# Graph attention with eight heads on one core: inputs and weights prepared per head or in quarters, and finer semaphores

## The chip, the cores and the metric

The kernel runs on one core of a Trainium2 chip. The metric is the device time of one execution in microseconds (us). A core has five engines with queues of their own: PE (matmul), ACT, DVE and POOL (elementwise work) and SP, which here only issues DMAs. They synchronise through semaphores. Matmuls write PSUM, which has eight banks of 128 x 512 float32 here.

## The reference

x is 2048 x 256, adj is 2048 x 2048 with about 0.8% nonzero entries, Wq, Wk and Wv are 256 x 2048 and Wout is 2048 x 256, all float32.

```
h = jnp.maximum(_layernorm(x, axis=-1), 0.0)
q = (h @ Wq).reshape(8, 2048, 256)          # k and v likewise
a = jnp.einsum('hnd,hmd->hnm', q, k) * 256 ** (-0.5)
a = a + adj + adj
mask = adj == 0.0
a = jnp.where(mask, -1000000.0, a)
a = jax.nn.softmax(a, axis=-1)
a = jnp.where(mask, 0.0, a)
out = jnp.einsum('hnm,hmd->hnd', a, v).transpose(1, 0, 2).reshape(2048, 2048)
y = x + out @ Wout
```

The reshape takes rows and not columns: head h is made of the 256 rows 256h to 256h+255 of x, each of which gives eight rows of q, k and v of that head. So head h needs only those 256 rows of the normalised x. The block of Wout for head h is its 256 rows 256h to 256h+255.

## The kernel before

Every float32 operand of a large matmul is split into two float16 parts, `hi` and `lo` (hi is the value rounded, lo is what is left), and a product is three matmuls: hi x hi, hi x lo, lo x hi. Weights are first scaled by a power of two, found from their largest absolute value.

**Ahead of the heads.** SP loads x (four DMAs), Wq, Wk, Wout and Wv, each in one DMA of 2 MB, into buffers that are used for something else later (`stage`: vw, a, bias, p_raw). DVE computes the row statistics of all of x (line 575), normalises it (595), finds the maximum of each weight along the row (`w_max`, line 584); POOL reduces it over the partitions (253), DVE makes the scale (`scale_of`), ACT writes the hi part of the whole 128 x 4096 weight (`w_part`, 432) and DVE the lo part (`split_w`, 609). PE transposes all of x (311). Wout's two parts go out to DRAM and come back one head at a time (260, 287). POOL multiplies the residual x in `y` by the output scale (257), and DVE divides it out at the very end (754).

**A head** is 16 row tiles of 128 rows (t = 0 to 15, u = t mod 2). PE projects q and k (`project_qk_pair`, 96 matmuls each for cp = 0 to 3), then V and its product with Wout (`project_v`, which alternates "V" and "F" units in the order `VF`). Each unit is one PSUM bank of four (`work`); ACT writes its hi part and DVE its lo part (`unit`), which frees the bank. For each tile PE makes the scores (24 matmuls of 512 columns, `scores`, lines 377 to 379) and two tiles later the product with V (`apply`, 16 matmuls of 512 columns and 16 of 256, interleaved, lines 387 and 389). Between the two stand, for tile t:

- DVE `softmax_shift` (717 to 725): adds the bias to the scores, takes the row maximum, and makes the shift of the exponent. Its two halves free two banks each.
- ACT `exp` (460, 463), then ACT `split_p` (471): the hi part of p, into the one buffer `p_hi`.
- The lo part of p: DVE `split_p` (733), or in head 0 POOL `lo_part` (272).
- DVE, still in `split_p`: the denominator (735) and its reciprocal (738).
- SP: one DMA transpose of p_hi (209) and one of p_lo (214) into pT.
- DVE `update_y` (747, 750): adds the product into y.

Both transposes of a tile raise one semaphore, `p_turned[u]`; ACT's next hi part and PE's `apply` wait for the two together:

```
act.wait_ge(p_turned[1 - u], 32 * (T // 2 * h + i + u))
act.activation(p_hi, a[:, u, :], ACT.Copy).then_inc(p_hi_ready, 1)
```

The order on each engine is the order of the code. In a tile of a loop of heads 1 to 7, DVE does `split_p(t + 1)`, then `softmax_shift(t + 2)`, then `update_y(t)`; ACT does `exp`, the load of a later bias, `split_p`.

**The bias.** In head 0 the bias of each tile is made from adj: SP loads it into `raw` (one buffer, `load_raw`, line 221), DVE makes a mask (667), ACT scales and reorders it (449), DVE puts the mask in (675), POOL stores it to `bias_dram` (267). Heads 1 to 7 load it from there (475). ACT does `bias_tile(t + 1)` right behind `exp(t)`, and DVE does `mask_tile(t + 2)`, `split_p(t + 1)`, `bias_tile(t + 2)`, `softmax_shift(t + 2)`.

## Time and profile before

| what | value |
|---|---|
| median of 3 runs (lowest to highest) | 1839.45 us (1836.14 to 1839.54) |
| span of the profiled execution, first to last instruction | 1838.0 us |
| the profiled execution's own time beside its span | not given apart; the median is 1.45 us above the span |
| PE busy | 1709.7 us (93%), 10272 matmuls |
| DVE, ACT, POOL busy | 1103.1 us (60%), 775.9 us (42%), 102.2 us (6%) |
| chain that ended last, by engine | PE 67%, issue 16%, DVE 7%, ACT 5%, DMA 2%, POOL 1% |
| mean granted TensorE clock | 0.984 of full |

A busy share is time in which an instruction of that engine was under way, over the span. "Issue" is time in which an engine waited for nothing that the profile shows. A timeline row gives the start of an instruction, its duration, engine, line, operation, what it writes and reads, and in brackets the idle time before it and what ended it.

### The profile page before, as it was taken

To read this page: it belongs to the slowest core of one execution; us is meant where nothing else is said; L and a number is where in the kernel's file an instruction comes from. 1 tells how busy PE (TensorE), PEld (TensorE's weight loads), DVE (VectorE), ACT (ScalarE), POOL (GpSimd) and SP (SyncE) were. 2 spreads that over 40 slices of the span, in tenths; PEclk is the share of its full clock that TensorE was granted. 3 is DMA by queue.
4 is the path that set the end of the run, shared out by engine and by line. 5 is a ranking of instruction groups with operands and counts; after the bars stand their busy time and mean duration, and the time that the engine had idled before them with its cause. 6 is when DMAs were issued, how large, how long until landed. Compare 5 with 4: busy or idle time off the path is not lost.

```text
span 1838.0 us, 29993 instructions
## 1 busy us (share of the span) xinstructions
PE 1709.7 (93%) x10272; PEld 1007.2 (55%) x10272; DVE 1103.1 (60%) x1839; ACT 775.9 (42%) x799; POOL 102.2 (6%) x69
## 2 busy tenths in 40 slices
PE   1768888899999999999999999999999999999996
PEld 1554444665557555764557555675557655575553
DVE  7856676356565566556565566655565566555664
ACT  2446666243444434433434434434433434433442
POOL 0213333100000000000000000000000000000000
PEclk9889999999999999999999999999999999999999
DMA  7138888348882688538883588727784488836884
GB/s 274 60 103 232 240 240 237 89 128 198 205 195 57 165 193 197 136 84 196 205 196 78 143 195 194 181 51 185 203 198 99 120 196 196 203 67 149 220 213 104
DMA packets 561860, 304.40 MB, mean 166 GB/s; under 512 B 535344, under 2 KB 541488, under 8 KB 542512
## 3 DMA queue, kind: packets, MB, share of 16 engines
q1 hardware_dynamic: 541856, 163.61, 43.7%
q10 hardware_dynamic: 16128, 117.45, 18.3%
q0 software_dynamic: 3856, 23.07, 3.4%
q8 instruction: 13, 0.21, 0.0%
q14 instruction: 7, 0.06, 0.0%
HBM read 148.90 MB, written 20.97 MB: 92 GB/s over the span
## 4 chain that ended last, share of the span: by engine, by line
PE 67%; issue 16%; DVE 7%; ACT 5%; DMA 2%; POOL 1%; ACTq 0%; DVEq 0%; SPq 0%; POOLq 0%
PE yps L387 18%; PE work L377 9%; PE yps L389 9%; PE work L379 9%; PE work L378 9%; PE work L322 4%; PE work L324 4%; PE work L323 3%; ACT p_raw L471 3%; PE work L335 1%; DMA pT<-p_raw 1%; PE work L337 1%; PE work L336 1%; DVE a L717 1%; DVE p_raw L733 1%
## 5 line engine op out<-in xcount | busy, mean ns | idle before, releaser
L387 PE MATMUL yps<-vw,pT 128*128 128x512 f16 x2048 | 684.8, 384 | 39.7 <-DMA pT<-p_raw 39.6
L389 PE MATMUL yps<-vw,pT 128*128 128x256 f16 x2048 | 564.2, 275 | 0.0
L460 ACT ACTIVATE a<-a,shift,kappa 128x2048 f32<-128x2048 f32 x128 | 268.0, 2094 | 672.8 <-DVE shift L725 672.8
L733 DVE TENSOR_TENSOR p_raw<-a,p_raw 128x2048 f16<-128x2048 f32 x112 | 256.7, 2292 | 369.3 <-ACT p_raw L471 369.3
L377 PE MATMUL work<-kT,qT 128*128 128x512 f16 x1024 | 390.4, 381 | 17.6 <-DVE kT L631 7.6
L378 PE MATMUL work<-kT,qT 128*128 128x512 f16 x1024 | 389.6, 380 | 0.0
L379 PE MATMUL work<-kT,qT 128*128 128x512 f16 x1024 | 389.4, 380 | 0.0
L387 PEld LDWEIGHTS yps<-vw,pT 128*128 128x128 f16 x2048 | 202.4, 99 | 291.7 <-issue 40.6
L717 DVE CUSTOM_DVE_ANT_0 a<-work,bias 128x1024 f32<-128x1024 f32 x256 | 304.4, 1222 | 70.0 <-PE work L379 40.0
L471 ACT ACTIVATE p_raw<-a 128x2048 f16<-128x2048 f32 x128 | 244.5, 1910 | 64.5 <-DMA pT<-p_raw 50.0
L389 PEld LDWEIGHTS yps<-vw,pT 128*128 128x128 f16 x2048 | 202.3, 99 | 35.7
L377 PEld LDWEIGHTS work<-kT,qT 128*128 (+1 forms) x1024 | 100.2, 98 | 155.9 <-issue 38.3
L379 PEld LDWEIGHTS work<-kT,qT 128*128 (+1 forms) x1024 | 100.5, 98 | 121.7 <-issue 1.6
L378 PEld LDWEIGHTS work<-kT,qT 128*128 (+1 forms) x1024 | 100.5, 98 | 107.6 <-issue 1.1
L747 DVE SCALAR_TENSOR_TENSOR y<-yps,rdenom,y 128x256 f32 (+1 forms) x128 | 61.9, 483 | 81.8 <-PE yps L389 76.0
L456 ACT ACTIVATE vT<-work 128x512 f16<-128x512 f32 x64 | 37.1, 594 | 106.8 <-PE work L324 106.8
L335 PE MATMUL work<-wo,vT 128*128 128x256 f16 x256 | 70.7, 276 | 11.7 <-DVE vw L633 11.7
L322 PE MATMUL work<-xT_hi,wv_hi 128*128 (+1 forms) x256 | 70.7, 276 | 6.4 <-DVE half_max L717 6.1
L322 PE MATMUL work<-xT_hi,wq_hi 128*128 (+1 forms) x256 | 71.8, 281 | 5.0 <-DVE qT L631 3.2
L272 POOL TENSOR_TENSOR p_raw<-a,p_raw 128x2048 f16<-128x2048 f32 x16 | 65.5, 4092 | 147.0 <-ACT p_raw L471 147.0
L323 PE MATMUL work<-xT_lo,wq_hi 128*128 (+1 forms) x256 | 71.8, 280 | 0.0
L324 PE MATMUL work<-xT_hi,wq_lo 128*128 (+1 forms) x256 | 71.7, 280 | 0.0
(96 smaller groups left out, 1624.6 us busy)
## 6 DMA issues: line engine op xcount, KB each, us to landing
bias<-bias_dram ACTq DMA_DIRECT2D x112, 1024.0 KB, 4.9
p_raw<-in_adj_dram SPq DMA_DIRECT2D x16, 1024.0 KB, 5.0
bias_dram<-bias POOLq DMA_DIRECT2D x16, 1024.0 KB, 4.7
pT<-p_raw SPq DMA_TRANSPOSE x256, 4.5
kT<-in_x_dram SPq DMA_DIRECT2D x4, 512.0 KB, 6.1
vw<-in_L_gnn_Wq_dram SPq DMA_DIRECT2D x1, 2048.0 KB, 13.2
a<-in_L_gnn_Wk_dram SPq DMA_DIRECT2D x1, 2048.0 KB, 17.7
p_raw<-in_L_gnn_Wout_dram SPq DMA_DIRECT2D x1, 2048.0 KB, 23.0
```

Of the source, the lines that this page charges most:

```text
L322: pe.matmul(o, hi, xT_hi[:, k, ds(x0, R)], start=(k == 0), stop=False)
L323: pe.matmul(o, hi, xT_lo[:, k, ds(x0, R)], start=False, stop=False)
L324: last = pe.matmul(o, lo, xT_hi[:, k, ds(x0, R)], start=False, stop=(k == KC - 1))
L377: pe.matmul(work[:, b, :], hi, kT[:, 0, k, cols], start=(k == 0), stop=False)
L378: pe.matmul(work[:, b, :], hi, kT[:, 1, k, cols], start=False, stop=False)
L379: last = pe.matmul(work[:, b, :], lo, kT[:, 0, k, cols], start=False, stop=(k == KC - 1))
L387: pe.matmul(yps[:, u, :], pT[:, u, 0, m, :], vw[:, m, :, :].rearrange("p s d -> p (s d)"), start=(m == 0), stop=False)
L389: last = pe.matmul(yps[:, u, D:2 * D], pT[:, u, 1, m, :], vw[:, m, 0, :], start=False, stop=(m == T - 1))
L460: act.activation(a[:, u, :], a[:, u, :], ACT.Exp, bias=shift[:, u:u + 1], scale=kappa[:, 0:1], accum_out=row_sum[:, u:u + 1])
L471: act.activation(p_hi, a[:, u, :], ACT.Copy).then_inc(p_hi_ready, 1)
L717: dve.tensor_tensor_reduce(a[:, u, cols], work[:, 2 * half:2 * half + 2, :].rearrange("p b n -> p (b n)"), bias[:, u, cols], 1.0, MASKED, ...
L733: dve.tensor_tensor(p_lo, a[:, u, :], p_hi, ALU.subtract).then_inc(p_split, 1)
```

## The change

1. **x** is no longer prepared whole. SP loads 256 rows; DVE and POOL (`row_scales`, which takes the inverse root by a power and two Newton steps) normalise them. For head 0 PE transposes them; for each later head the 256 rows are loaded by POOL, normalised and split while the head before runs, and turned by one DMA transpose on SP (`turn_x`), for which PE waits ahead of the next head's projections.
2. **Weights** Wq, Wk and Wv are loaded and split in quarters. The scale comes from the sum of squares (ACT Square with its accumulator), summed over the partitions by a matmul with ones; PE can project from one quarter while the next is being split.
3. **Wout** is loaded, scaled and split 256 rows per head (`wo_square`, `sum_wo`, `wo_scale`, `wo_high`, `wo_low`), never stored. Its scale differs by head, so DVE multiplies the reciprocal of the denominator by it (`rden`, `rdenom`); POOL's scaling of y and DVE's last division are gone.
4. **Bias**: `raw` has two buffers and is loaded from ACT's queue. Head 0 stores the bias of the even tiles only. Head 1 makes the odd ones once more from adj, and stores them; POOL also makes the lo part of p in head 1.
5. **Semaphores**: p_hi and p_lo have semaphores of their own (`hi_turned`, `lo_turned`). `apply` runs its 16 hi matmuls, then waits for lo, then runs its 16 lo matmuls.
6. The loop over a head's tiles is cut into several loops with the preparation of the next head between them; heads 0, 1 and 7 are written out, heads 2 to 6 are a loop.

```diff
...
             def turn_hi(made, applied, u):
...
-                sp.dma_start_transpose(pT[:, u, 0, :, :], p_hi).then_inc(p_turned[u], 16)
+                sp.dma_start_transpose(pT[:, u, 0, :, :], p_hi).then_inc(hi_turned[u], 16)
...
-                sp.dma_start_transpose(pT[:, u, 1, :, :], p_lo).then_inc(p_turned[u], 16)
...
+                sp.dma_start_transpose(pT[:, u, 1, :, :], p_lo).then_inc(lo_turned[u], 16)
...
+            def turn_x(g):
+
+                sp.wait_ge(x_split, g)
+                sp.sem_inc(turn_steps, 1)
+                sp.dma_start_transpose(xT[:, :, :, :, :].rearrange("p s j k n -> p (s j k) n"),
+                                       x_sp[:, :, :].rearrange("p s d -> p (s d)")
+                                       ).then_inc(xT_turned, 16)
+
+            def rest_of_head(h, start):
+                with sp.Fori(start, T // 2 - 1) as j:
+                    pair(h, j)
+                turn_x(h + 1)
+                pair(h, T // 2 - 1)
...
+            sp.dma_start(x_nat[:, :, :], x_rows[0]).then_inc(x_loaded, 16)
+            for n in range(2):
+                for s in range(CP):
+                    load_w(n, s)
+            sp.dma_start(wo_f[:, :, :], wo_rows[0]).then_inc(wo_loaded, 16)
+            sp.dma_start(raw[:, 0, :], adj_t[0, 0]).then_inc(raw_loaded[0], 16)
+            for s in range(CP):
+                load_w(2, s)
+            sp.dma_start(raw[:, 1, :], adj_t[0, 1]).then_inc(raw_loaded[1], 16)
...
-            def lo_part(t, u):
-                pool.wait_ge(p_hi_ready, t + 1)
+            def lo_part(h, c, u):
+                g = T * h + 2 * c + u
+                pool.wait_ge(p_hi_ready, g + 1)
+                if not (isinstance(c, int) and h == 0 and c == 0 and u == 0):
+
+                    pool.wait_ge(lo_turned[1 - u], 16 * (T // 2 * h + c + u))
                 pool.tensor_tensor(p_lo, a[:, u, :], p_hi, ALU.subtract).then_inc(p_split, 1)
...
+            def first_head(c):
+
+                lo_part(0, c, 0)
+                lo_part(0, c, 1)
+                store_bias(c + 1, 0, 2 * c + 3)
+
+            def second_head(c):
+                lo_part(1, c, 0)
+                store_bias(c, 1, T + c + 1)
...
+            def project_first():
+
+                for w in range(2):
+                    for s in range(CP):
+                        pe.wait_ge(w_split[w], s + 1)
+                        for dc in range(KC):
+                            use = KC * (CP * w + s) + dc
+                            pe.wait_ge(bank_free, use + 1)
+                            project(use % 4, w, s, P * dc)
+                        if s == CP - 2:
+                            pe.wait_ge(w_squared[w + 1], CP)
+                            if w == 1:
+
+                                pe.wait_ge(wo_squared, 1)
+                            sum_squares(CP * (w + 1), CP + w).then_inc(w_summed[w + 1], 1)
...
             def apply(h, i, u):
-
                 pe.wait_ge(y_free, T * h + 2 * i + u + 1)
-                pe.wait_ge(p_turned[u], 32 * (T // 2 * h + i) + 32)
+                pe.wait_ge(hi_turned[u], 16 * (T // 2 * h + i) + 16)
                 for m in range(T):
                     pe.matmul(yps[:, u, :], pT[:, u, 0, m, :], vw[:, m, :, :].rearrange("p s d -> p (s d)"),
                               start=(m == 0), stop=False)
+                pe.wait_ge(lo_turned[u], 16 * (T // 2 * h + i) + 16)
+                for m in range(T):
                     last = pe.matmul(yps[:, u, D:2 * D], pT[:, u, 1, m, :], vw[:, m, 0, :],
                                      start=False, stop=(m == T - 1))
                 last.then_inc(y_filled, 1)
...
+                    pairs(h, 0, 3)
+                    sum_wo(h + 1)
+                    pairs(h, 3, T // 2 - 1)
+                    pe.wait_ge(xT_turned, 16 * h + 16)
                     project_qk_pair(h + 1, 0)
...
-                    act.wait_ge(p_turned[1 - u], 32 * (T // 2 * h + i + u))
+
+                    act.wait_ge(hi_turned[1 - u], 16 * (T // 2 * h + i + u))
+                    act.wait_ge(p_split, T * h + t)
                 act.activation(p_hi, a[:, u, :], ACT.Copy).then_inc(p_hi_ready, 1)
...
+            squares(0, 0)
+            squares(0, 1)
+            squares(0, 2)
+            xT_hi()
+            squares(0, 3)
+            w_high(0, 0)
+            w_high(0, 1)
+            squares(1, 0)
+            squares(1, 1)
+            w_high(0, 2)
+            units_first(0, 0)
+            squares(1, 2)
+            w_high(0, 3)
+            squares(1, 3)
+            units_first(0, 1)
+            w_high(1, 0)
+            units_first(0, 2)
+            w_high(1, 1)
+            units_first(0, 3)
+            w_high(1, 2)
+            squares(2, 0)
+            units_first(1, 0)
+            w_high(1, 3)
+            squares(2, 1)
+            squares(2, 2)
+            units_first(1, 1)
+            squares(2, 3)
+            wo_square(0)
+            units_first(1, 2)
+            units_first(1, 3)
+            act.wait_ge(scales_ready, 1)
+            bias_tile(0, 0, 0)
+            w_high(2, 0)
...
+            def scale_of(n):
+
                 s = wscale[:, n:n + 1]
-                link(dve.tensor_scalar(s, wall[:, n:n + 1], LEAST[n], None, ALU.max))
-                link(dve.tensor_scalar(s.bitcast(i32), s.bitcast(i32), 0x7f800000, None, ALU.bitwise_and))
+                dve.wait_ge(w_summed[n], 1)
+                link(dve.tensor_reduce(s, sums[:, CP * n:CP * n + CP], AX.X, ALU.add))
+                link(dve.tensor_scalar(s, s, LEAST[n] * LEAST[n], None, ALU.max))
+                link(dve.tensor_scalar(s.bitcast(i32), s.bitcast(i32), 1, None, ALU.arith_shift_right))
+                link(dve.tensor_scalar(s.bitcast(i32), s.bitcast(i32), HALF_BIAS, None, ALU.add))
+                link(dve.tensor_scalar(s.bitcast(i32), s.bitcast(i32), EXPONENT, None, ALU.bitwise_and))
...
+            def split_p(kind, h, t, i, u):
                 g = T * h + t
-                if not first:
+                if kind not in ("first", "second"):
                     dve.wait_ge(p_hi_ready, g + 1)
+
+                    dve.wait_ge(lo_turned[1 - u], 16 * (T // 2 * h + i + u))
                     dve.tensor_tensor(p_lo, a[:, u, :], p_hi, ALU.subtract).then_inc(p_split, 1)
                 dve.wait_ge(denom_ready, g + 1)
                 dve.scalar_tensor_tensor(out=denom[:, u:u + 1], in0=mask_exp[:, u:u + 1], scalar=n_masked[:, ds(t, 1)],
                                          in1=row_sum[:, u:u + 1], op0=ALU.mult, op1=ALU.add).then_inc(denom_summed, 1)
                 dve.wait_ge(denom_summed, g + 1)
-                dve.reciprocal(rdenom[:, ds(t, 1)], denom[:, u:u + 1]).then_inc(rdenom_ready, 1)
-
-            def update_y(h, t, u, last):
-
...
+                    loop(kind, h, 0, 2)
+                    row_stats(h + 1)
+                    loop(kind, h, 2, 3)
+                    normalize(h + 1)
+                    loop(kind, h, 3, 4)
+                    wo_scale(h + 1)
+                    loop(kind, h, 4, 5)
+                    x_low(h + 1)
+                    loop(kind, h, 5, 6)
+                    wo_low(h + 1)
+                    loop(kind, h, 6, end)
...
```

**Where instructions move.** On DVE, inside the loop over the tiles of heads 2 to 6 (the first tile of a pass): `a` is the scores with the bias, `p_raw` and `p_sp` hold p's parts, `ISA` and `REGISTER_ALU` are waits, register steps or raw encodings. Before:

```order
L733 TENSOR_TENSOR p_raw<-a,p_raw 128x2048 [waits p_hi_ready]
L735 ISA [waits denom_ready]
L735 SCALAR_TENSOR_TENSOR denom<-mask_exp,n_masked,row_sum 128x1
L738 REGISTER_ALU [waits denom_summed]
L738 RECIPROCAL rdenom<-denom 128x1
L713 ISA
L715 ISA [waits bias_loaded0]
L717 ISA a,half_max<-work,bias 128x1024 [waits bank_filled]
```

And with the change, the same place in the loop:

```order
L960 ISA [waits p_hi_ready]
L961 TENSOR_TENSOR p_sp<-a,p_sp 128x2048 [waits lo_turned0]
L963 ISA [waits denom_ready]
L963 SCALAR_TENSOR_TENSOR denom<-mask_exp,n_masked,row_sum 128x1
L966 RECIPROCAL rden<-denom 128x1 [waits denom_summed]
L968 ISA [waits rden_ready]
L968 TENSOR_TENSOR rdenom<-rden,s_out_inv 128x1
L938 ISA
L942 ISA [waits bias_loaded0]
L944 ISA a,half_max<-work,bias 128x1024 [waits bank_filled]
```

A multiplication of `rden` by `s_out_inv` and a wait for the reciprocal come to stand between the reciprocal and the first half of `softmax_shift`, and the wait for `p_hi` becomes an instruction of its own ahead of the lo part.

On ACT, from its first weight to the first bias tile. Before:

```order
L428 ACTIVATE std<-var_e 128x16
L432 ACTIVATE wq_hi<-vw,wscale 128x4096
L440 ACTIVATE xT_hi<-turn 128x512 x2
L432 ACTIVATE wk_hi<-a,wscale 128x4096
L440 ACTIVATE xT_hi<-turn 128x512 x6
L456 ACTIVATE qT<-work 128x512 x2
L456 ACTIVATE kT<-work 128x512 x2
L456 ACTIVATE qT<-work 128x512 x2
L456 ACTIVATE kT<-work 128x512 x2
L432 ACTIVATE pT<-p_raw,wscale 128x4096
L456 ACTIVATE qT<-work 128x512 x2
L456 ACTIVATE kT<-work 128x512 x2
```

And with the change (its first rows; `wsq` takes a sum of squares):

```order
L539 ACTIVATE wq_hi,wsq<-vw 128x1024 x3
L513 ACTIVATE xT<-turn 128x512
L539 ACTIVATE wq_hi,wsq<-vw 128x1024
L544 ACTIVATE wq_hi<-vw,wscale 128x1024 x2
L539 ACTIVATE wk_hi,wsq<-a 128x1024 x2
L544 ACTIVATE wq_hi<-vw,wscale 128x1024
L574 ACTIVATE qT<-work 128x512 x2
L539 ACTIVATE wk_hi,wsq<-a 128x1024
L544 ACTIVATE wq_hi<-vw,wscale 128x1024
L539 ACTIVATE wk_hi,wsq<-a 128x1024
L574 ACTIVATE qT<-work 128x512 x2
L544 ACTIVATE wk_hi<-a,wscale 128x1024
```

Each hi part of 4096 columns falls into quarters, squares stand ahead of them, and units of the projection (`qT`) stand between quarters of the weights that PE has not used yet.

## Rows read from the trace of the kernel before

**Rows 1.** Windows: PE, PEld, DVE, ACT, POOL busy, clock, DMA share, GB/s.

```profile
core 0: us, PE busy (x) PEld busy (x) DVE busy (x) ACT busy (x) POOL busy (x), PEclk, DMA share, GB/s
0.00:137.49 137.49, 71.73 (x468) 52.74 (x469) 101.68 (x151) 51.68 (x53) 19.61 (x17) 0.92 0.42 145
137.49:332.25 194.76, 161.86 (x829) 82.83 (x828) 125.43 (x212) 117.19 (x74) 64.75 (x28) 0.94 0.86 238
332.25:541.21 208.96, 206.92 (x1232) 120.16 (x1233) 119.14 (x200) 84.04 (x93) 5.50 (x3) 0.99 0.64 156
541.21:1600.54 1059.33, 1048.59 (x6403) 619.98 (x6401) 620.38 (x1041) 432.29 (x480) 3.61 (x5) 1.00 0.65 160
1600.54:1838.00 237.46, 220.58 (x1346) 131.53 (x1344) 136.50 (x237) 90.73 (x100) 8.70 (x16) 0.98 0.64 152
```

**Rows 2.** Timeline, DVE, ACT and PE, up to the first scores.

```profile
16.38 4.42 DVE L584 TENSOR_REDUCE wmax<-vw 128x1 f32<-128x4096 f32 x1 [2.16 <-DMA vw<-in_L_gnn_Wq_dram]
...
27.19 0.15 DVE L603 TENSOR_SCALAR wscale<-wscale 128x1 int32<-128x1 int32 x1
...
27.76 3.71 ACT L432 ACTIVATE wq_hi<-vw,wscale 128x4096 f16<-128x4096 f32 x1 [13.29 <-DVE wscale L605]
...
34.38 4.48 DVE L609 SCALAR_TENSOR_TENSOR wq_lo<-vw,wscale,wq_hi 128x4096 f16<-128x4096 f32 x1
...
85.30 0.61 PE L377 MATMUL work<-kT,qT 128*128 128x512 f16 x1 [7.56 <-DVE kT L631]
```

**Rows 3.** The page's groups, ACT: the hi part of a unit.

```profile
L456 ACT ACTIVATE vT<-work 128x512 f16<-128x512 f32 x64 | 37.1, 594 | 106.8 <-PE work L324 106.8
```

**Rows 4.** Timeline, DVE and POOL: a one-column operation beside POOL's lo part.

```profile
109.81 4.06 POOL L272 TENSOR_TENSOR p_raw<-a,p_raw 128x2048 f16<-128x2048 f32 x1 [12.79 <-ACT p_raw L471]
...
110.88 3.01 DVE L735 SCALAR_TENSOR_TENSOR denom<-mask_exp,n_masked,row_sum 128x1 f32<-128x1 f32 x1
```

**Rows 5.** Timeline, ACT, head 0: exp, bias, exp, then two hi parts.

```profile
176.49 2.10 ACT L460 ACTIVATE a<-a,shift,kappa 128x2048 f32<-128x2048 f32 x1 [3.12 <-DVE shift L725]
...
178.77 3.99 ACT L449 ACTIVATE bias<-p_raw,s_bias 128x2048 f32<-128x2048 f32 x1
...
188.77 2.10 ACT L460 ACTIVATE a<-a,shift,kappa 128x2048 f32<-128x2048 f32 x1 [2.37 <-DVE shift L725]
...
210.70 1.91 ACT L471 ACTIVATE p_raw<-a 128x2048 f16<-128x2048 f32 x1 [3.35 <-DMA pT<-p_raw]
...
223.75 1.91 ACT L471 ACTIVATE p_raw<-a 128x2048 f16<-128x2048 f32 x1 [3.25 <-DMA pT<-p_raw]
```

**Rows 6.** Timeline, head 2: two exps on ACT, a tile on DVE, scores on PE.

```profile
617.98 2.10 ACT L460 ACTIVATE a<-a,shift,kappa 128x2048 f32<-128x2048 f32 x1 [6.24 <-DVE shift L725]
...
622.48 2.29 DVE L733 TENSOR_TENSOR p_raw<-a,p_raw 128x2048 f16<-128x2048 f32 x1 [3.40 <-ACT p_raw L471]
...
624.69 0.22 DVE L735 SCALAR_TENSOR_TENSOR denom<-mask_exp,n_masked,row_sum 128x1 f32<-128x1 f32 x1
...
625.35 1.23 DVE L717 CUSTOM_DVE_ANT_0 a<-work,bias 128x1024 f32<-128x1024 f32 x1 [0.17 <-issue]
...
626.50 1.22 DVE L717 CUSTOM_DVE_ANT_0 a<-work,bias 128x1024 f32<-128x1024 f32 x1
...
626.73 0.39 PE L377 MATMUL work<-kT,qT 128*128 128x512 f16 x1
...
639.05 2.10 ACT L460 ACTIVATE a<-a,shift,kappa 128x2048 f32<-128x2048 f32 x1 [6.22 <-DVE shift L725]
```

**Rows 7.** Timeline, ACT, head 7: two exps, two tiles apart.

```profile
1718.43 2.10 ACT L460 ACTIVATE a<-a,shift,kappa 128x2048 f32<-128x2048 f32 x1 [5.99 <-DVE shift L725]
...
1739.11 2.09 ACT L460 ACTIVATE a<-a,shift,kappa 128x2048 f32<-128x2048 f32 x1 [5.99 <-DVE shift L725]
```

**Rows 8.** The chain of waits at the end.

```profile
1818.07 4.50 DMA pT<-p_raw
...
1829.52 0.49 DVE y L747
```

847 lines of the change are left out of this document (526 added, 321 removed).

## The prediction

> **What bounds the kernel now.** I read the windows first [rows 1], cut where the program changes: up to the exp of tile 1 of head 0 (137.49), to the product of its tile 14 (332.25), then head 1, heads 2 to 6, and the rest. PE is busy 71.7 of 137.5 us in the first, 161.9 of 194.8 in the second, and 1048.6 of 1059.3 in heads 2 to 6. So about 66 us are idle before head 0's loop, 33 in it, 11 in five heads.
>
> PE being 99% busy there does not make it the bound, and that is the timeline's to say. In head 2 two tiles take 639.05 - 617.98 = 21.07 us, 10.54 each. PE begins its scores at 626.73, and DVE began the second half of `softmax_shift` at 626.50, which is when the first two banks came free [rows 6]: PE starts 0.23 us after the release. In head 7, with the same matmuls, two tiles take 20.68, 10.34 each [rows 7]; there h is a constant and fewer register steps stand between the instructions. So heads 1 to 6 run at the pace of a ring, not of PE: exp, hi part (ACT), lo part, denominator, reciprocal, `softmax_shift` (DVE), and again exp. The ring is 0.2 us longer than what PE has shown it can do.
>
> In head 0 another ring holds: exp(t), ACT's bias of t + 1 (3.99), DVE's bias and `softmax_shift`, exp(t + 1): 188.77 - 176.49 = 12.28 us. Later a third one is longer: hi part (1.91), POOL's lo part (4.06), lo transpose, and the next hi part, which waits for the DMA: 223.75 - 210.70 = 13.05 [rows 4, 5], which leaves 7.1 for the transpose with its latencies.
>
> **The change, part by part** (against the span of 1838.0).
>
> *Up to exp(1) of head 0: -47.* Wq had landed by 16.38, behind 2 MB of x [rows 2]; now 0.25 MB stands ahead, so at that rate (4 MB in 16.4) it is whole by about 9.5. Then come the last square (a quarter of 3.71 and an accumulator read, 1.1), the sum on PE, seven steps of DVE at 0.2 with their waits (0.15 each alone), a hi part of 1.0 and a lo part of 1.2, a quarter of 4.48 [rows 2]: the first projection starts at about 16. From 10.5 on ACT paces it: 9 squares at 1.1, 8 hi parts at 1.0, 16 units at 0.59 [rows 3], 0.7 for Wout, 28 us, plus some 8 of waits (two scales, and a PE at 1.2 GHz while it is half idle). First scores at about 46, against 85.30 [rows 2]: -39. From there to exp(1) it was 52.2; I make it 44, since Wv's lo part no longer stands as one piece of 4.5 ahead of the mask, and Wout's way through DRAM and the second table load are gone, while a bias (3.99), four hi quarters and `wo_high` go in between V units that need 16 x 12 x 256 columns, 21 us at 2.4 GHz. Bounds: -36 (each wait as long again) and -56 (ACT without waits).
> The many loads speak against this part. Wq's 2 MB in one DMA came within about 5 us of x's last quarter, and I take the same rate for 512 KB. The Trainium skill, "DMA: Bandwidth & Descriptors" (Measured), says to batch into at least 1 MiB for 75% of peak; by it, as an estimate, Wq would land 1 to 2 us later.
>
> *Head 0's loop: -20.* ACT's next hi part now waits for the hi transpose and for the lo part, not for the lo transpose. That ring falls to lo part and lo transpose, 4.06 + 7.1 = 11.2, under 12.28. The order of `exp` and bias on ACT is unchanged, so the bias ring stays: 14 x 12.28 = 172, plus 3 to the product of tile 14, where its hi matmuls can start before the lo transpose lands: 175 against 194.76. That half of the bias is not stored gives nothing by itself here. Bounds: -8 (the third ring stays) and -24.
>
> *Head 1: +3.* An ACT bias of 3.99 goes in between its V units; PE has four banks of lead, I take +3. Its loop has the long ring only for odd tiles, so PE paces it, 14 x (10.34 - 10.54) = -3. DMA: the share of 0.65 over heads of 211.9 us is 8.6 us a tile; in head 0 it is 0.86 of 13 = 11.2 with one more load and store, so 1.3 for each. Head 1 now has half a load and half a store more: 9.9 of 10.4, nearly full, +3. Bounds -3 and +12.
>
> *Heads 2 to 6: +12.* The multiplication by `s_out_inv` with its wait goes into the ring, between reciprocal and `softmax_shift`. From the denominator (624.69) to `softmax_shift` (625.35) are two such steps, 0.66 [rows 6], so 0.33 for one more; 70 tiles, +23. Against it, five of seven passes of DVE's loop now have a constant index; what constants save is bounded by 10.54 - 10.34 = 0.2 [rows 6, 7], and I take it for 50 tiles, -10, and the rest rounds to +12. Bounds: -14 (all at 10.34) and +30 (0.33 and 0.1 for the extra wait ahead of the lo part, nothing given back). The next head's preparation costs nothing while it falls into waits: DVE waits 3.40 for each hi part and ACT 6.2 for each shift [rows 6]; each piece is under 2.5. Without this cover it is 8 us a head. The transpose of x goes into SP's queue ahead of tile 14's, with half their size, in a pause of the DMAs.
>
> *Head 7 and the end: 0.* The ring is 0.33 longer in 14 tiles, +4.5. At the end, the lo transpose (from 1818.07, 4.50) held the whole last product, 6.8 us up to 1829.52 [rows 8]; now two thirds of its columns are done before, -4, and the last division goes, -0.4.
>
> Sum: 1838.0 - 47 - 20 + 3 + 12 + 0 = 1786. The median stands 1.45 above the span: **1787**.
>
> **The rivals.**
> *A. The ring takes the whole 0.43 and part of the preparation shows,* in 84 tiles: +36 for heads 2 to 7 and the head 1 bound: 1787 - 16 + 36 + 4 = 1811. For it: the ring has no slack. Against: constants. 0.20.
> *B. Constants bring heads 2 to 6 to PE's pace:* 1787 - 26 = 1761. Head 7's rows speak for it, the added step against. 0.10.
> *C. The split semaphores do not do what they say:* the one buffer p_hi still ties hi and lo together, head 0 stays at 13.05 and head 1, whose lo parts POOL makes too, takes 11.2 or more a tile: 1787 + 14 x 0.8 + 14 x 0.8 = 1809, up to 1834 if head 1 runs at 13.05. 0.07.
> *D. POOL and DVE block each other.* DVE's denominator, one column, took 3.01 us beside POOL's lo part and ended with it (both at 113.9) [rows 4]; alone it takes 0.22 [rows 6]. If denominator or multiplication meet POOL's 4.06 in all 28 tiles of heads 0 and 1, at 2 us each, that is +56: 1843. In my count DVE has done both before POOL starts. The Trainium skill, "SBUF — State Buffer" (Who interferes with whom), states that a DVE instruction with two SBUF inputs contends with a GpSimd instruction that reads SBUF, and the loser waits for the whole of it; by that rule the new multiplication, with two such inputs, is exposed as well, and the trace agrees for the denominator. 0.02.
> *E. Slower: DVE's lo part waits for the lo transpose before it* (a new wait). It has 10.54 - 2.29 - 4.50 = 3.75 of slack [rows 6, 8]. Behind it stand the denominator, `softmax_shift` and so PE. A transpose of over 8.25 costs its excess in each of 84 tiles; the 51 of gain are gone at 8.9, and at 9.5 the time is 1787 + 105 = 1892. Head 0's 7.1 under full DMAs stays below. 0.03.
>
> **How the numbers follow.** The forecast has 0.58, with 1772 to 1802 as its own range. A, B and C have 0.37, and with them 1762 to 1813 holds 8 in 10; D and E lie outside. About 0.2% (3.7 us) is what a measurement of this kernel can tell from no change. Slower needs D or E: 0.04. Within 0.2% needs D or the top of C: 0.01. Faster 0.95.
>
> **What would show it.** Exp of tile 1 of head 0 near 90; head 0's exps 12.3 apart, with no wait for a DMA ahead of the hi parts; head 1's 10.4 to 10.7; heads 2 to 6 near 10.7, with PE's scores still 0.23 after DVE's second half; head 7 near 10.65. Exps 10.35 apart in heads 2 to 6 would make the ring's +12 wrong; first scores after 60 would make the first part wrong; lo parts that wait for a DMA on DVE would be E.

## The result, and the profile after

The changed kernel takes 1819.87 us (median of 4 runs, 1818.30 to 1824.55); the kernel before, beside it, 1838.70 (4 runs). The ratio is 0.9899, 95% interval 0.9887 to 0.9911: 19 us faster, where 52 were forecast and a time between 1762 and 1813. The profiled execution has a span of 1816.2 us against 1838.0.

The windows of the changed kernel, cut at the exp of tile 1 of head 0, then at the exp of tile 0 of heads 1, 2 and 7 (us, busy time of PE, PEld, DVE, ACT, POOL, clock, DMA share, GB/s):

```profile
core 0: us, PE busy (x) PEld busy (x) DVE busy (x) ACT busy (x) POOL busy (x), PEclk, DMA share, GB/s
0.00:90.87 90.87, 62.42 (x452) 45.84 (x453) 58.80 (x113) 57.18 (x79) 8.55 (x21) 0.98 0.50 168
90.87:316.38 225.51, 189.60 (x1088) 106.51 (x1087) 147.33 (x269) 129.68 (x97) 73.20 (x34) 0.96 0.72 171
316.38:542.29 225.91, 212.83 (x1285) 125.99 (x1283) 131.54 (x239) 119.27 (x109) 77.42 (x38) 0.98 0.79 192
542.29:1615.53 1073.24, 1050.69 (x6413) 621.12 (x6411) 649.29 (x1195) 441.00 (x501) 28.31 (x58) 1.00 0.65 160
1615.53:1816.20 200.67, 183.08 (x1036) 100.06 (x1033) 112.20 (x201) 76.25 (x79) 8.76 (x16) 0.98 0.69 167
```

and the same five stretches of the kernel before:

```profile
0.00:137.49 137.49, 71.73 (x468) 52.74 (x469) 101.68 (x151) 51.68 (x53) 19.61 (x17) 0.92 0.42 145
137.49:369.32 231.83, 198.93 (x1092) 109.33 (x1091) 141.79 (x239) 129.25 (x93) 69.51 (x30) 0.94 0.75 206
369.32:581.07 211.75, 209.72 (x1283) 124.05 (x1281) 124.04 (x208) 86.46 (x98) 0.74 (x1) 1.00 0.65 160
581.07:1640.39 1059.32, 1048.58 (x6403) 619.97 (x6401) 620.38 (x1040) 432.28 (x481) 3.61 (x5) 1.00 0.65 160
1640.39:1838.00 197.61, 180.73 (x1036) 101.15 (x1033) 115.25 (x201) 76.26 (x79) 8.70 (x16) 0.98 0.71 170
```

By stretch the change gives -46.6, -6.3, +14.2, +13.9 and +3.1. The forecast had -47 for the first, -20 for head 0's loop with its end, +3 for head 1, +12 for heads 2 to 6 and 0 for the rest. So two terms were missed, by 13.7 and by 11.2. Here and below, "exp t" is the exp of tile t on ACT, which marks the pace of a head. Up to exp 1 all went as said; PE's first projection and its first scores, against 85.30 [rows 2]:

```profile
17.19 0.37 PE L386 MATMUL work<-xT,wq_hi 128*128 128x256 f16 x1 [3.94 <-issue]
...
48.92 0.39 PE L454 MATMUL work<-kT,qT 128*128 128x512 f16 x1 [2.42 <-DVE kT L858]
```

**Head 0** falls into two parts. From exp 1 to exp 15 it took 172.5 against 181.4, and I had said 172: the bias ring (12.19 a tile now) holds and the third ring is gone. But from exp 15 to exp 0 of head 1 it took 53.0 against 50.5, where about 40 were needed for the -20. The chain of waits says why:

```profile
253.40 21.19 DMA xT<-x_sp
...
274.63 0.39 PE work L386
```

The transpose of x for head 1 landed 21.19 us after its issue, and PE's projections started with it, after 13.6 us of idle time. PE does the product of tile 14 behind them, so that it began at 281.76, 18.4 behind exp 15, where the forecast's sum had 3. SP's own rows show the issues around it, the last but one of which held SP for 14.81:

```profile
251.73 1.40 SPq L210 DMA_TRANSPOSE pT<-p_sp  x1
253.40 4.48 SPq L221 DMA_TRANSPOSE xT<-x_sp  x1
259.45 14.81 SPq L205 DMA_TRANSPOSE pT<-p_sp  x1
274.36 1.94 SPq L210 DMA_TRANSPOSE pT<-p_sp  x1
```

ACT had issued two loads of 1 MB into that moment, bias tile 0 and a raw tile for head 1:

```profile
256.37 0.34 ACTq L592 DMA_DIRECT2D bias<-bias_dram  x1
...
257.56 0.33 ACTq L569 DMA_DIRECT2D raw<-in_adj_dram  x1
```

and the DMA view of 240 to 290 gives the medians from issue to landing:

```profile
raw<-in_adj_dram ACTq DMA_DIRECT2D x1, 1024.0 KB, 17.0
pT<-p_sp SPq DMA_TRANSPOSE x7, 4.3
xT<-x_sp SPq DMA_TRANSPOSE x1, 21.2
```

The transposes of x for heads 2 to 7 took 3.2 to 5.5 us, and nothing waited for them.

**Head 1** took 225.9 against 211.8: 29.6 against 26.2 from exp 0 to exp 1, 155.4 against 147.4 from exp 1 to exp 15, and 40.9 against 38.2 from there to head 2. Its tiles 2 to 15 took 11.1 a tile where I let PE pace them at 10.34. The waits from exp 1 to exp 15 (us, times, longest):

```profile
POOL p_sp L313 <- DMA pT<-p_sp: 71.7, 10, 11.0
...
ACT p_sp L589 <- DMA pT<-p_sp: 19.4, 8, 3.8
...
ACT p_sp L589 <- POOL p_sp L313: 9.3, 3, 3.8
```

POOL's lo part waits for the lo transpose before it, up to 11.0 us, and behind POOL's lo part wait ACT's next hi part and PE's product.

**Heads 2 to 6** are near the forecast. Their 14 steps from exp 1 to exp 15 average 10.70, as was said, in two kinds: exps 2 to 5, where DVE's loop runs over a register, come 11.05 apart, the ten behind them 10.56. DVE from the denominator to `softmax_shift`, in a register pass and in a constant one:

```profile
586.58 0.21 DVE L963 SCALAR_TENSOR_TENSOR denom<-mask_exp,n_masked,row_sum 128x1 f32<-128x1 f32 x1
586.83 0.17 DVE L966 RECIPROCAL rden<-denom 128x1 f32<-128x1 f32 x1
587.11 0.16 DVE L968 TENSOR_TENSOR rdenom<-rden,s_out_inv 128x1 f32 x1
587.62 1.22 DVE L944 CUSTOM_DVE_ANT_0 a<-work,bias 128x1024 f32<-128x1024 f32 x1 [0.35 <-issue]
...
588.77 1.22 DVE L944 CUSTOM_DVE_ANT_0 a<-work,bias 128x1024 f32<-128x1024 f32 x1
```

```profile
693.68 0.21 DVE L963 SCALAR_TENSOR_TENSOR denom<-mask_exp,n_masked,row_sum 128x1 f32<-128x1 f32 x1
693.93 0.16 DVE L966 RECIPROCAL rden<-denom 128x1 f32<-128x1 f32 x1
694.13 0.16 DVE L968 TENSOR_TENSOR rdenom<-rden,s_out_inv 128x1 f32<-128x1 f32 x1
694.45 1.22 DVE L944 CUSTOM_DVE_ANT_0 a<-work,bias 128x1024 f32<-128x1024 f32 x1 [0.16 <-issue]
```

1.04 and 0.77 us against 0.66 before [rows 6]. PE's scores still start 0.23 after DVE's second half (589.00 behind 588.77). Head 7's exps come 10.69 apart, against 10.34 [rows 7]; from exp 15 to the end it is 24.5 against 26.7.

### The profile page after: what moved, and what is told of

Read it like the earlier page. It is cut to its first block, busy times and chain, and to the rows that moved or that the text cites. A ratio compares the mean times of both kernels' runs of the same rounds, so it can differ in the third digit from the quotient of the medians.

```text
span 1816.2 us, 30174 instructions
## 1 busy us (share of the span) xinstructions
PE 1698.6 (94%) x10264; PEld 999.5 (55%) x10264; DVE 1099.2 (61%) x2017; ACT 823.4 (45%) x861; POOL 196.2 (11%) x167
## 4 chain that ended last, share of the span: by engine, by line
PE 52%; issue 17%; ACT 11%; DMA 8%; DVE 7%; POOL 2%; SPq 1%; ACTq 1%; DVEq 1%; POOLq 0%
PE yps L463 12%; ACT p_sp L589 6%; PE yps L467 6%; PE work L454 6%; DMA pT<-p_sp 6%; PE work L456 6%; PE work L455 6%; PE work L386 4%; PE work L388 4%; PE work L387 4%; DVE a L944 3%; ACT bias L561 2%; POOL p_sp L313 2%; PE work L398 1%; PE work L400 1%
## 5 line engine op out<-in xcount | busy, mean ns | idle before, releaser
L463 PE MATMUL yps<-vw,pT 128*128 128x512 f16 x2048 | 464.6, 380 | 7.5 <-DMA pT<-p_sp 7.4
L961 DVE TENSOR_TENSOR p_sp<-a,p_sp 128x2048 f16<-128x2048 f32 x96 | 220.1, 2292 | 316.0 <-ACT p_sp L589 316.0
L463 PEld LDWEIGHTS yps<-vw,pT 128*128 128x128 f16 x2048 | 200.3, 98 | 248.2 <-issue 11.2
L589 ACT ACTIVATE p_sp<-a 128x2048 f16<-128x2048 f32 x128 | 244.4, 1909 | 60.3 <-DMA pT<-p_sp 19.4
L467 PE MATMUL yps<-vw,pT 128*128 128x256 f16 x2048 | 247.5, 275 | 14.5 <-DMA pT<-p_sp 14.5
L467 PEld LDWEIGHTS yps<-vw,pT 128*128 128x128 f16 x2048 | 200.6, 98 | 69.5 <-DMA pT<-p_sp 20.4
L313 POOL TENSOR_TENSOR p_sp<-a,p_sp 128x2048 f16<-128x2048 f32 x32 | 135.1, 4222 | 287.4 <-ACT p_sp L589 190.6
L977 DVE SCALAR_TENSOR_TENSOR y<-yps,rdenom,y 128x256 f32<-128x256 f32 (+1 forms) x128 | 61.6, 481 | 89.5 <-PE yps L467 86.3
L561 ACT ACTIVATE bias<-raw,s_bias 128x2048 f32<-128x2048 f32 x24 | 96.2, 4010 | 0.0
L386 PE MATMUL work<-xT,wq_hi 128*128 128x256 f16 x256 | 72.0, 281 | 18.8 <-DMA xT<-x_sp 13.6
L398 PE MATMUL work<-wo,vT 128*128 128x256 f16 x256 | 70.6, 276 | 17.2 <-DVE vw L860 14.2
L895 DVE SCALAR_TENSOR_TENSOR bias<-mask,bias 128x2048 f32<-128x2048 uint8 x24 | 55.1, 2295 | 37.3 <-ACT bias L561 37.0
L858 DVE TENSOR_TENSOR qT<-work,qT 128x512 f32 (+1 forms) x64 | 43.4, 690 | 52.3 <-ACT qT L574 52.2
## 6 DMA issues: line engine op xcount, KB each, us to landing
raw<-in_adj_dram SPq DMA_DIRECT2D x2, 1024.0 KB, 13.1
pT<-in_L_gnn_Wv_dram SPq DMA_DIRECT2D x4, 512.0 KB, 12.6
```

The source lines that it names most:

```text
L313: pool.tensor_tensor(p_lo, a[:, u, :], p_hi, ALU.subtract).then_inc(p_split, 1)
L386: pe.matmul(o, hi, xT[:, 0, :, k, :], start=(k == 0), stop=False)
L463: pe.matmul(yps[:, u, :], pT[:, u, 0, m, :], vw[:, m, :, :].rearrange("p s d -> p (s d)"), start=(m == 0), stop=False)
L467: last = pe.matmul(yps[:, u, D:2 * D], pT[:, u, 1, m, :], vw[:, m, 0, :], start=False, stop=(m == T - 1))
L561: act.activation(bias[:, u, :].rearrange("p (c r) -> p c r", c=H), raw[:, u, :].rearrange("p (r c) -> p c r", c=H), ACT.Copy, scale=s_bias ...
L961: dve.tensor_tensor(p_lo, a[:, u, :], p_hi, ALU.subtract).then_inc(p_split, 1)
```

## The experiments

Stretches of the profiled executions, in us: A up to exp 1 of head 0; B exps 1 to 15 of head 0; C from there to exp 0 of head 1; D head 1 (its exp 0 to head 2's); E heads 2 to 6; F head 7, exps 0 to 15; G the end; xT is the time from issue to landing of the transpose of x for head 1. The medians are of 4 to 10 runs; A to G are of one profiled execution each, which lies within 5.1 us of the median, except in e6 (16.1 above it). The changed kernel was timed once, and the experiments in later batches; the kernel before, timed in each batch, moved between 1838.7 and 1840.7. So 2 us between two rows of the table mean nothing.

| kernel | median | A | B | C | D | E | F | G | xT |
|---|---|---|---|---|---|---|---|---|---|
| before | 1838.7 | 137.5 | 181.3 | 50.5 | 211.8 | 1059.3 | 171.0 | 26.7 | - |
| changed | 1819.9 | 90.9 | 172.5 | 53.0 | 225.9 | 1073.2 | 176.2 | 24.5 | 21.2 |
| e1 | 1813.7 | 90.5 | 172.6 | 41.4 | 237.7 | 1073.2 | 176.2 | 24.3 | 6.8 |
| e2 | 1799.8 | 90.8 | 171.9 | 52.7 | 227.1 | 1058.1 | 172.0 | 25.3 | 20.4 |
| e3 | 1814.1 | 93.4 | 172.6 | 49.5 | 220.9 | 1073.3 | 176.2 | 25.0 | 18.3 |
| e4 | 1836.6 | 90.7 | 177.3 | 42.9 | 242.7 | 1075.9 | 176.7 | 26.8 | 9.8 |
| e5 | 1800.9 | 90.6 | 172.2 | 41.7 | 215.2 | 1073.1 | 176.2 | 25.4 | 6.6 |
| e6 | 1819.1 | 91.7 | 215.2 | 45.7 | 211.1 | 1069.0 | 176.3 | 24.6 | 10.7 |
| e7 | 1776.8 | 93.0 | 172.6 | 42.9 | 211.4 | 1058.1 | 172.0 | 25.6 | 6.6 |
| e8 | 1837.4 | 138.4 | 174.1 | 43.6 | 213.8 | 1069.2 | 172.6 | 25.3 | - |
| e9 | 1811.0 | 93.3 | 172.1 | 45.5 | 223.8 | 1069.8 | 176.0 | 24.2 | 13.1 |
| e10 | 1801.6 | 90.6 | 170.9 | 50.1 | 225.9 | 1064.1 | 170.5 | 25.4 | 17.5 |
| e11 | 1772.8 | 91.1 | 170.7 | 40.2 | 213.6 | 1058.6 | 168.7 | 22.8 | 6.7 |
| e12 | 1798.7 | 93.4 | 176.7 | 48.9 | 211.1 | 1069.8 | 175.7 | 25.0 | 6.6 |
| e13 | 1802.3 | 93.3 | 172.0 | 40.4 | 219.4 | 1073.1 | 176.2 | 25.5 | 6.4 |
| e14 | 1814.5 | 91.6 | 172.4 | 50.2 | 229.2 | 1073.1 | 176.2 | 24.4 | 18.8 |
| e15 | 1768.1 | 92.9 | 172.1 | 43.1 | 211.4 | 1055.3 | 168.4 | 22.9 | 6.6 |

### e1: the transpose of x for head 1 one pair of tiles earlier

```
-                sp.Fori(1, T // 2 - 1): pair(0, j)
-                turn_x(1); pair(0, T // 2 - 1)
+                sp.Fori(1, T // 2 - 2): pair(0, j)
+                turn_x(1); pair(0, T // 2 - 2); pair(0, T // 2 - 1)
```

> The changed kernel with one thing moved: in head 0, SP issues the transpose of x for head 1 ahead of the transposes of tiles 12 and 13 instead of tiles 14 and 15. In the changed kernel it took 21.2 us to land there (3.4 us in the later heads), PE was idle for 13.6 us in front of the projections of head 1, and the hi transpose of tile 14 took 16.8 us. Theory BURST: it is slow because the load of bias tile 0, the load of the next raw tile and a store stand in the same moment. Then the early one lands in under 10 us, PE's wait is gone (under 3 us), the exp of tile 15 to the exp of tile 0 of head 1 shrinks from 52.99 to about 42, and the time is 1808 to 1812 against 1819.9. Rival ALWAYS: a transpose of x between head 0's loads and stores takes some 20 us wherever it stands; then it holds the hi transpose of tile 12 back instead, head 0's loop grows by 10, and the time stays at 1817 to 1822.

1813.7, ratio 0.9857 (0.9841 to 0.9874). The transpose landed in 6.8 us and C fell to 41.4, as BURST has it; the time is 2 us over what it expected. The early transpose was not free of company: POOL's store stood 1.8 us ahead of it, as in the changed kernel, and a raw load 4.2 us behind it, as there (SP's row, then ACT's):

```profile
228.76 4.45 SPq L221 DMA_TRANSPOSE xT<-x_sp  x1
...
232.94 0.34 ACTq L576 DMA_DIRECT2D raw<-in_adj_dram  x1
```

What it lacks is the load of bias tile 0 between them, so store and raw load alone do not make the stall. And D grew by 11.8: in head 1's first tiles a lo and a hi transpose took 18.0 and 13.1 us. The profiled execution gave back all it had gained, the median of the runs kept 6 us.

### e2: the multiplication out of DVE's ring

```
                 dve.reciprocal(rden[:, u:u + 1], ...)
-                dve.wait_ge(rden_ready, g + 1)
-                dve.tensor_tensor(rdenom[:, ds(t, 1)], rden, s_out_inv, ALU.mult)
...
                         update_y(h, t, u)
+                        scale_rden(h, t + 1, 1 - u)
```

> The changed kernel with the multiplication by s_out_inv and its wait taken out of DVE's ring: it is done after the update of y, where DVE waits for the hi part anyway. Theory RING: from the denominator to the first half of softmax_shift it was 1.04 to 1.16 us in the dynamic tiles and 0.77 to 0.89 in the constant ones; it falls by 0.3. In heads 2 to 6 the four tiles at 11.05 go to 10.7, the ten at 10.58 go to 10.4 (PE's pace), head 7 from 10.70 to 10.4: 5 x (1.4 + 1.8) + 14 x 0.3 = 20, time about 1800. Rival PE: PE or something else sets the 10.58 of the constant tiles already; then only the dynamic tiles and head 7 gain, 5 x 1.4 + 4 = 11, time about 1809. Rival NOTHING: under 3 us, 1817 or more.

1799.8, ratio 0.9786 (0.9763 to 0.9809), 20 us below the changed kernel, as RING has it. The register tiles go from 11.05 to 10.72, the constant ones from 10.56 to 10.31, head 7's from 10.69 to 10.39. E falls by 15.2, F by 4.2. DVE in a register pass of head 2, with no step left behind the reciprocal:

```profile
586.48 0.21 DVE L963 SCALAR_TENSOR_TENSOR denom<-mask_exp,n_masked,row_sum 128x1 f32<-128x1 f32 x1
586.72 0.16 DVE L966 RECIPROCAL rden<-denom 128x1 f32<-128x1 f32 x1
587.21 1.23 DVE L944 CUSTOM_DVE_ANT_0 a<-work,bias 128x1024 f32<-128x1024 f32 x1 [0.33 <-issue]
```

0.73 us instead of 1.04.

### e3: two buffers for the lo part in head 1

```
+        p_lo_odd = raw[:, 0, 0:N // 2].bitcast(f16)
-                    pool.wait_ge(lo_turned[1 - u], 16 * (T // 2 * h + c + u))
+                    pool.wait_ge(lo_turned[u], 16 * (T // 2 + c))   # head 1
```

> The changed kernel with a second buffer for the lo part of p in head 1 alone (the odd tiles use raw's first buffer, which is idle there), so that POOL's lo part no longer waits for the lo transpose of the tile before. Head 1's exps 1 to 15 took 155.4 us, 11.1 a tile, against 147.4 in the kernel before. Theory LO RING: POOL's lo part (4.07) and the lo transpose with its latencies (7) make 11.1 a tile. Then head 1's loop falls to 146 to 149, time about 1811. Rival DMA: the DMA share of 0.93 is the bound and the transposes are slow for it (6.7 us against 4.5); then the loop stays at 153 or more and the time at 1817 or more.

1814.1, ratio 0.9866 (0.9849 to 0.9882). Exps 1 to 15 of head 1 took 148.4, as LO RING has it, and D fell by 5. The same bytes move in less time (DMA share 0.98 and 236 GB/s in these exps, against 0.93 and 224), so the share of 0.93 did not bound head 1. D fell by less than the loop (7.0), and the time is 3 us over the 1811 expected.

### e4: the finer semaphores undone

```
                 pe.wait_ge(hi_turned[u], ...)
+                pe.wait_ge(lo_turned[u], ...)
                 for m in range(T): (hi matmul m, lo matmul m)
...
                     act.wait_ge(hi_turned[1 - u], ...)
+                    act.wait_ge(lo_turned[1 - u], ...)
```

> The changed kernel with the finer semaphores undone: the product with V waits for both transposes of its tile ahead of its first matmul and alternates hi and lo matmuls as before, and ACT's next hi part waits for both. Theory SPLIT: ACT's ring of hi part, POOL's lo part and lo transpose (13.05) is back in heads 0 and 1. Head 0's loop grows from 172.5 to about 180 to 184, head 1's from 155.4 by 10 to 28, the end by 2 to 4; heads 2 to 6 stay within 1 us each. Time 1840 to 1855. Rival: the split is worth nothing where the bias ring or the DMAs set the pace; head 0 and head 1 each within 3 us, time 1820 to 1828.

1836.6, ratio 0.9989 (0.9978 to 1.0001): undoing the split costs 17 us, under the 20 to 35 expected. D grows by 16.8, B by 4.7, E by 2.7 and G by 2.3. Against these 26 us C is 10.1 shorter, with a transpose of x that landed in 9.8: here the raw load stood 5.8 us behind it and not 4.2. So the 17 us are a sum with that in it, and not the worth of the split alone.

### e5 and e14: POOL's two loads for head 2 ahead of head 1's tiles

```
-            second_head(0)
-            load_rows(2)
+            load_rows(2)
+            second_head(0)
```

e5 has the edit of e1 as well, e14 has this one alone.

> The early transpose of x for head 1 (as in the run before of that name), and POOL's two loads for head 2 (256 rows of x, 256 rows of Wout) moved from behind the first two tiles of head 1 to ahead of them, when the DMAs are idle. With the early transpose alone, head 0's end shrank by 11.6 us and head 1 grew by 11.8: there these two loads, a bias load and a raw load stood within 5 us, and a lo and a hi transpose took 18.0 and 13.1 us. Theory BURST: without the two loads in that place no transpose of head 1's first tiles takes over 9 us, head 1 (exp of tile 0 to that of head 2) takes 222 to 227 instead of 237.7, and the time is 1802 to 1809. Rival: the stall moves to another place; head 1 stays over 232 and the time at 1811 or more.

> The changed kernel with POOL's two loads for head 2 moved ahead of head 1's first tiles, and nothing else. Together with the early transpose of x they gave 1800.9, the early transpose alone 1813.7. Theory TWO BURSTS: the two stalls are independent; this one is worth what the pair has over the early transpose alone, 10 to 13: head 1 takes 213 to 218 instead of 225.9, the time is 1807 to 1811. Rival ONE: the stall in head 1 depends on when head 1 starts; here under 5 us are gained, 1815 or more.

e5: 1800.9, ratio 0.9792 (0.9776 to 0.9809), a little better than expected. D is 215.2, where 222 to 227 were, and head 1 paces at 10.28 a tile with one lo buffer and all its DMA traffic. POOL still waits in its ring, but shorter (exps 1 to 15 of head 1):

```profile
POOL p_sp L320 <- DMA pT<-p_sp: 57.8, 10, 6.9
...
ACT p_sp L596 <- DMA pT<-p_sp: 10.2, 7, 3.0
```

e14: 1814.5, ratio 0.9856 (0.9835 to 0.9877). Its first tiles were free of the stall (lo transpose 6.5 us against 12.3), but lo transposes of 9.4 and 9.5 came in later tiles, and D was 229; the profiled execution (1819.2) gained nothing, while in the median 5 us were gained, half of what TWO BURSTS asks and a little over ONE's. So the transposes of head 1 depend on where the plain transfers fall between them, not on the two loads alone.

### e13: the transpose left, the loads beside it moved

```
-                        if u == 0: act.wait_ge(bias_stored[0], ...); load_bias(0, 0)
-                    elif tile == T + 1: load_raw(1, 0, 1, T)
...
             def start_head(kind, h):
+                load_bias(0, 0)            # kind "second"
                 units_qk(h)
+                load_raw(1, 0, 1, T)       # kind "second"
```

> The changed kernel with the transpose of x for head 1 left where it is, and the two loads that were issued 3 and 4 us behind it (bias tile 0 and the raw tile for head 1, 1 MB each) moved to ACT's work for head 1, when the DMAs are idle. Theory LOADS BESIDE: the transpose took 21.2 us, and the hi transpose of tile 14 16.8, because of those loads. Then they land in under 8 us, PE's 13.6 us of wait shrink to under 4, exp of tile 15 to exp of tile 0 of head 1 falls from 53.0 to 41 to 44, and the time to 1808 to 1813. Rival PLACE: three transposes behind one another at this place are slow by themselves (the one of x reads and writes another shape); the landing stays over 15 us and the time at 1817 or more.

1802.3, ratio 0.9808 (0.9787 to 0.9829). C is 40.4. The DMA view of 240 to 290:

```profile
pT<-p_sp SPq DMA_TRANSPOSE x8, 5.1
xT<-x_sp SPq DMA_TRANSPOSE x1, 6.4
```

This is the cause shown from the other side: same transpose, same place, and 6.4 us instead of 21.2 without two loads behind it. The time is under the 1808 to 1813 expected, because D fell too, by 6.5; why was not looked into. Over the kernels C follows the landing: 6.4 to 6.8 goes with 40.2 to 43.1 (only e12 has 48.9, which stays open), 9.8 with 42.9, 10.7 with 45.7, 13.1 with 45.5, 18.8 with 50.2, 21.2 with 53.0.

e13 moves the two loads together, but the other traces bear on which of them matters. The store stands 1.8 us ahead in all of these. With the raw load alone, 4.2 us behind, the transpose took 6.6 to 6.8 (five kernels); with the bias load alone, 3.0 us behind, 10.7 (e6); with both, 17.5 to 21.2 in five kernels and 13.1 in e9. As read from these traces, the bias load alone makes a short stall and the pair the long one. How long differs between kernels with the same offsets, and why is not shown.

### e6 and e12: all of the bias stored in head 0

```
                 lo_part(0, c, 0)
+                store_bias(c, 1, 2 * c + 2)
                 lo_part(0, c, 1)
                 store_bias(c + 1, 0, 2 * c + 3)
...
-            start_head("second", 1); head("second", 1)
+            start_head("third", 1); head("third", 1)
```

e12 also issues head 0's raw loads from SP, behind the hi transpose, instead of from ACT.

> The changed kernel with the half-stored bias undone: head 0 stores the bias of all 16 tiles, and head 1 loads it and runs like heads 2 to 6, with DVE's lo part. Theory HEAD 1: half the bias in head 1 costs what head 1 is longer than the later heads, 225.9 against 214.5, and head 0 needs nothing from the stores that it was spared, since its bias ring of 12.19 holds anyway: its loop within 3 us of 172.5. Then about 11 us are gained: 1806 to 1811. Rival DMA: with 16 stores head 0's DMAs (share 0.81 now, 0.85 in the kernel before) slow the transposes, its loop goes to 178 or more, and the time stays at 1814 to 1822.

> The run with all 16 tiles of the bias stored in head 0 had head 0 tiles of 20 to 22 us in turn with tiles of 13, transposes of 10.3 us and raw loads of 7.6, where the kernel before with the same traffic had 5.4 and 4.9. Here its raw loads of head 0 go back from ACT's queue to SP's, behind the hi transpose of their tile. Theory QUEUE: a plain load in a queue of its own beside the stores slows the transposes, one in the queue of the transposes does not. Then no tile of head 0 takes over 15 us, its loop (exps 1 to 15) takes 172 to 180 instead of 215, and the time is 1790 to 1800. Rival TRAFFIC: the amount alone makes the stall (a load and a store per tile at 12.2 us a tile), and tiles of 20 us stay; 1812 or more.

e6: 1819.1, ratio 0.9909 (0.9873 to 0.9945), its runs between 1815.6 and 1840.8. Head 1 fell to 211.1, more than expected; head 0's loop took 215, with single steps of 20 to 22, in the profiled execution. That was one of its longer ones (1835.2; six of the nine runs lie between 1815.6 and 1819.4), so B is shorter in most of them. e12: 1798.7, ratio 0.9772 (0.9757 to 0.9787), B 176.7, one step of 17.0 left, where none over 15 was expected, and the rest at 12.2 to 12.8. The DMA view of head 0 in e6, then in e12:

```profile
raw<-in_adj_dram ACTq DMA_DIRECT2D x12, 1024.0 KB, 7.6
...
pT<-p_sp SPq DMA_TRANSPOSE x27, 10.6
```

```profile
raw<-in_adj_dram SPq DMA_DIRECT2D x12, 1024.0 KB, 5.7
...
pT<-p_sp SPq DMA_TRANSPOSE x27, 6.8
```

The same bytes in another queue: 10.6 against 6.8 for a transpose. The time and B are where QUEUE has them, and TRAFFIC is out. But e12 changes two things, the queue and the moment: SP's loads stand behind the issue of its transposes, while ACT's can fall into it. Which of the two it is was not separated. So my "half of the bias not stored gives nothing by itself" is wrong for this kernel, whose raw loads stand in ACT's queue (B 215 against 172.5), and nearly right with them on SP (176.7). The version with the whole bias in head 0 and SP's raw loads is 21 us faster than the changed kernel.

### e8: the kernel before with the finer semaphores alone

```
-                sp.dma_start_transpose(pT[:, u, 0], p_hi).then_inc(p_turned[u], 16)
+                sp.dma_start_transpose(pT[:, u, 0], p_hi).then_inc(hi_turned[u], 16)
...
                     dve.wait_ge(p_hi_ready, g + 1)
+                    dve.wait_ge(lo_turned[1 - u], ...)
```

> The kernel before with the finer semaphores alone: hi and lo transposes with semaphores of their own, the product with V as 16 hi matmuls and then 16 lo matmuls, ACT's hi part waits for the hi transpose and the lo part before it, POOL's and DVE's lo part for the lo transpose before it. Theory SPLIT: the third ring of head 0 (13.05) falls under the bias ring (12.28), so that the exps of tiles 1 to 15 take 172 to 174 instead of 181.4; the end is 2 to 4 us shorter; DVE's ring of heads 1 to 7 gets one more wait, 0 to 0.1 a tile, 0 to 9 us. Time 1824 to 1834 against 1839.5. Rival: the split is worth nothing in the kernel before, 1836 to 1843.

1837.4, ratio 0.9985 (0.9976 to 0.9995). B fell to 174.1 and C to 43.6, 14 us together, and G by 1.4, as SPLIT has it. But D, E and F grew by 13.5: the one more wait ahead of DVE's lo part, in a ring without slack, costs 0.14 a tile in heads 2 to 6 and 0.12 in head 7 and eats the gain. The expected 0 to 9 was too low, and the time came out where the rival had it, for another reason.

### e9 and e10: the order of the two waits, and loops cut into passes

```
+                    dve.wait_ge(lo_turned[1 - u], ...)       # e9
                     dve.wait_ge(p_hi_ready, g + 1)
-                    dve.wait_ge(lo_turned[1 - u], ...)
...
-                    loop(kind, h, 0, 2)                       # e10
+                    loop(kind, h, 0, 1); loop(kind, h, 1, 2)
-                    loop(kind, h, 0, end)                     # head 7
+                    for n in range(end): loop(kind, h, n, n + 1)
```

> The changed kernel with DVE's two waits ahead of the lo part in the other order: first for the lo transpose of the tile before, which is long done by then, then for the hi part, so that the wait that ends last is the last. Theory WAIT: in the order of the change the second wait costs 0.1 to 0.13 a tile behind the hi part, in the ring (the kernel before with the finer semaphores alone lost 0.13 a tile in heads 1 to 7). Then heads 2 to 6 are shorter by 14 x 0.12 each and head 7 too: 10 us in all, time 1808 to 1812 against 1819.9. Rival: a wait that is met already costs nothing there, 1817 to 1822.

> The changed kernel with DVE's loops cut into single passes wherever it still runs over a register: the first two passes of heads 0 to 6 and all of head 7. Theory CONSTANTS: a pass with a constant index saves DVE 0.3 to 0.5 a tile in the ring (tiles 2 to 5 of heads 2 to 6 take 11.05, tiles 6 to 15 take 10.58). Then tiles 2 to 5 go to 10.58 as well and head 7 from 10.70 to 10.55: 5 x 4 x 0.47 + 14 x 0.13 = 11, time 1807 to 1811. Rival: tiles 2 to 5 are slow for something else that stands there (PE's or ACT's own loops), and stay at 11.0: 1817 to 1822.

e9: 1811.0, ratio 0.9851 (0.9833 to 0.9869), but E fell only by 3.4 and F by 0.2. That is 0.05 a tile: the order gives back a part of the wait's price; most of the 9 us came in C, where the transpose of x happened to land in 13.1. The number came out and the reason did not. e10: 1801.6, ratio 0.9799 (0.9777 to 0.9820), more than expected. The register tiles went from 11.05 to 10.59, E fell by 9.1, F by 5.7: head 7's tiles went to 10.28.

### e7, e11 and e15: together

e7 is e2, e3 and e5 in one; e11 adds e9 and e10; e15 is e11 with the cut loops in head 7 alone.

> Four edits together on the changed kernel: multiplication by s_out_inv out of DVE's ring, early transpose of x for head 1, second lo buffer in head 1, early loads for head 2. If they add up: 1819.9 - 20 (ring) - 11.6 (PE's wait at the end of head 0) - 6 (lo ring of head 1) - 3 = 1779, and 1776 to 1785. If head 1 gives back what head 0 gains, as in the run with the early transpose alone: 1789 to 1795.

> The four edits of the run with all together (1776.8), and the two waits in the other order and DVE's loops cut into single passes. In that run the constant tiles take 10.33, which I take for PE's pace, the four dynamic ones of a head 10.72, head 7's 10.40. Theory PE: the dynamic tiles go to 10.33, 20 x 0.39 = 8, and head 7's lose 0.07, 1; nothing more, since PE sets the pace: 1766 to 1770. If the ring still sets it, the swap takes another 0.1 from every tile: 1758 to 1762.

> As the run with all edits, the other order of the waits and the cut loops (1772.8), but with DVE's loops cut in head 7 alone. In heads 3 to 6 of that run DVE stood idle for 6.3 us ahead of the second tile, with nothing to wait for, and exp 1 to exp 2 took 11.3 to 12.3 instead of 10.3. Theory CODE: the longer body of the loop over heads makes DVE wait for its own instructions there; without the cut in heads 2 to 6 the 1 to 2 us a head are back, and the four dynamic tiles a head cost 0.3 each more: 4 x 1.5 against 5 x 1.2, the same time within 2 us, 1770 to 1775. If it is under 1769, the cut costs more than it brings; over 1776, less.

e7: 1776.8, ratio 0.9655 (0.9637 to 0.9672): they add up. e11: 1772.8, 0.9637 (0.9622 to 0.9651), a little over what was expected; e15: 1768.1, 0.9615 (0.9600 to 0.9629), the fastest of all, 52 us below the changed kernel. e15's time lies just under 1769, the mark below which the cut in heads 2 to 6 was to cost more than it brings, and E is 3.3 shorter than in e11. In e11 in head 3, DVE from the shift of tile 1 to the lo part of tile 1, with ACT's hi part between them:

```profile
751.94 0.21 DVE L968 TENSOR_SCALAR shift<-row_max,neg_kappa 128x1 f32<-128x1 f32 x1
...
754.73 1.91 ACT L605 ACTIVATE p_sp<-a 128x2048 f16<-128x2048 f32 x1 [0.17 <-ACT mask_exp L596]
...
758.45 2.29 DVE L976 TENSOR_TENSOR p_sp<-a,p_sp 128x2048 f16<-128x2048 f32 x1 [6.29 <-issue]
```

DVE stood idle for 6.29 us without a releaser. The hi part that it needs was ready at 756.64, so 1.8 of them cost time. The packets of instruction loads in its page are 44 against 37 in e7; that DVE waited for its own code there is a reading, not shown by itself.

## Why the prediction was wrong

- *Up to exp(1), -47:* right, -46.6. First projection at 17.19 (16 said), first scores at 48.92 (46), the rest 42 (44).
- *Head 0's loop, -20:* wrong by 13.7. The failed step is the one sentence on the transpose of x, "in a pause of the DMAs". I priced it by its own size and took its place in SP's queue for a place in time. It stood 3 and 4 us ahead of two loads of 1 MB and landed after 21.2. e1 and e13 take the cause away from either side and C falls by 11.6 and 12.6. The ring part of the term was right (172.5 for 172).
- *Head 1, +3:* wrong by 11.2, above its bound of +12. I let PE pace the loop, though head 1 has the ring that I had just priced for head 0, POOL's lo part and the lo transpose, at 11.2; only rival C used it. It measured 11.1, and cost 8.0 of the 11.2: I had the loop at no change (-3 for PE's pace, +3 for the DMAs). The start grew by 3.4, near the +3 said; the 2.8 from exp 15 to head 2 were not in the forecast, and no run explains them. The length of the ring is the latency of a transpose among loads: 6.9 in the mean here in exps 1 to 15, 4.4 in the kernel before, and 6.1 in e5, where a tile fell to 10.28. e3 loosens the ring, e5 the transposes, and each takes head 1 down by 5 to 11.
- *Heads 2 to 6, +12:* +13.9, but out of two sizes that were both too small. That the two misses nearly cancel is luck. A register tile pays 0.51 more than before: the multiplication 0.33 (e2; 0.33 forecast) and the extra wait, 0.14 by e8, which I had only in the bounds. A constant pass saves 0.46 (e10), not 0.2: I had bounded it by taking head 7's 10.34 for the shortest that PE allows, and e10's head 7 takes 10.28 with two steps more in the ring.
- *Head 7 and the end, 0:* +3.1. The ring cost 5.2 (4.5 said). Of -4.4 at the end 2.2 came. SP issued the last hi transpose at 1796.28 and the last lo one at 1798.47: only what PE does in these 2.2 us can move ahead of the lo parts, and I had counted two thirds of the product.
- *The rivals:* C did not happen as a whole (e4 shows what it would be), though its 11.2 a tile for head 1 did. D happened once, in head 1's first tile: DVE's denominator took 4.08 us, from 321.59, beside POOL's lo part of 4.08. E did not; DVE's lo part waited for no transpose. A was added up too low: with head 1 at its bound of +12, 9 more than the +3 of the forecast and not 4, it gives 1816, which lies outside the range, near what came, though not by what A says. And B's 1761 lies just under the range that was to hold it. The rival that was missing is the one that came, a transpose that waits among loads. The kernel before had it: its own lo transpose in head 0, issued 0.15 us behind POOL's store, took 6.9 in the median, against 4.5 in the later heads; I had 7.1 for it and did not ask why. Wq's last quarter was issued at 3.01 and took 8.2 to land, at 11.2, where I had it by 9.5. The Trainium skill, "DMA: Bandwidth & Descriptors" (Measured), on batches of at least 1 MiB would by the prediction's estimate have had it 1 to 2 us later: by that rule, the trace agrees (1.7 later), though no run isolates the size as the reason. The stretch up to exp 1 did not suffer from it.

## What to carry to other kernels

Where a transpose by DMA feeds an engine that waits, price it by the transfers that will be issued around it, not by its size, and keep plain loads in its queue or in another moment. In a ring without slack, count every wait and register step at 0.1 to 0.5 us a turn, and put off-ring whatever is needed only later (20 us here for one small multiplication). If two stretches share one mechanism, use the ring you priced for the first in the second too.

## What the runs showed of the hardware

The same load beside the transposes cost them 3.8 us in the median, issued by ACT, that it did not cost issued by SP between them (e6 and e12, profiled executions). The queues of the changed kernel on its page (packets, MB, share of 16 engines), first SP's, with all the transposes, then ACT's, whose bytes are those of its 126 loads of 1 MB:

```profile
q1 hardware_dynamic: 546048, 147.10, 42.8%
q10 hardware_dynamic: 18144, 132.13, 21.0%
```

The first has 269 bytes a packet, the second 7.3 KB. The Trainium skill, "DMA: Bandwidth & Descriptors" (Queues, rings and completion order), says that a DMA engine goes round between the queues that have work, one whole packet at a time. If the rule's packets are the ones that the profile counts, which nothing here shows, then by that rule a transpose beside a load in another queue gives way to 7.3 KB for each of its small packets; e6 against e12 agrees, and no run here isolates it.

In these traces a transpose of p is slow when a raw load is issued while SP is still issuing the transpose. In e14's head 1 three lo transposes were issued like this (SP),

```profile
375.97 2.58 SPq L210 DMA_TRANSPOSE pT<-p_sp  x1
...
400.70 2.58 SPq L210 DMA_TRANSPOSE pT<-p_sp  x1
...
425.75 2.64 SPq L210 DMA_TRANSPOSE pT<-p_sp  x1
```

and ACT's raw loads 1.92, 1.83 and 2.61 us behind them, the third after the 2.64 us of SP's issue were all but over:

```profile
377.89 0.34 ACTq L569 DMA_DIRECT2D raw<-in_adj_dram  x1
...
402.53 0.34 ACTq L569 DMA_DIRECT2D raw<-in_adj_dram  x1
...
428.36 0.34 ACTq L569 DMA_DIRECT2D raw<-in_adj_dram  x1
```

The three transposes landed in 9.4, 9.5 and 4.3 us; a fourth, from 445.58 with the load 1.83 behind it, in 9.4. Over all kept traces, 27 transposes of p had a raw load of ACT's issued over 0.2 us ahead of the end of their own issue, and took 4.9 to 18.0 us, 9.4 in the median. 37 had it behind that, up to 4.2 us from their start, and took 4.3 in the median; apart from four of e6's, at 9.0 to 15.2, none took over 6.1. This pattern was read, not set by an experiment. And a store by POOL, issued 0.15 us ahead of a lo transpose in seven tiles of e14's head 1, goes with 6.8 to 7.7 us for it.
